# The last chunk's second branch: left and right halves in turn, or whole and then in two 256-column pieces

**Trace summary.** How to read it: one execution, slowest core, us unless ns; L and a number is a source line. 1 busy time by engine, 2 the same in 40 slices (tenths; PEclk the granted TensorE clock), 3 DMA queues, 4 the chain that set the end, 5 groups by cost and what they waited for, 6 DMA issues and landing times.

```text
span 406.0 us, 5313 instructions
## 1 busy us (share of the span) xinstructions
PE 400.9 (99%) x1851; PEld 333.3 (82%) x1851; DVE 228.4 (56%) x320; ACT 198.1 (49%) x265; POOL 20.3 (5%) x27
## 2 busy tenths in 40 slices
PE   8999999999999999999999999999999999999996
PEld 5888888888888888888888888888888888888885
DVE  4987574852748335582456815568066580666432
ACT  5876376523674145740466405763066720757044
POOL 0002000020000100010000200002000020000100
PEclk9999999999999999999999999999999999999999
DMA  7999865760757607494174832758335682440100
GB/s 278 416 401 415 336 208 181 245 247 1 228 187 261 204 0 265 148 291 174 38 264 138 307 131 69 241 169 293 107 112 198 204 298 66 151 163 0 53 0 26
DMA packets 23530, 76.24 MB, mean 188 GB/s; under 512 B 2976, under 2 KB 3744, under 8 KB 23520
## 3 DMA queue, kind: packets, MB, share of 16 engines
q1 hardware_dynamic: 21744, 71.45, 50.8%
q0 software_dynamic: 1200, 3.93, 2.6%
q10 hardware_dynamic: 576, 0.72, 0.5%
HBM read 73.99 MB, written 2.10 MB: 187 GB/s over the span
## 4 chain that ended last, share of the span: by engine, by line
PE 98%; DMA 1%; DVE 1%; ACT 0%; issue 0%; ACTq 0%
PE agg L583 26%; PE agg L584 26%; PE agg L585 25%; PE merged L669 3%; PE agg L618 3%; PE agg L628 3%; PE agg L623 3%; PE layer L656 2%; PE layer L657 2%; PE layer L660 2%; DMA x_raw<-x_units 1%; PE agg L600 0%; PE layer L688 0%; PE agg L604 0%; PE merged L677 0%; PE agg L609 0%
## 5 line engine op out<-in xcount | busy, mean ns | idle before, releaser
L583 PE MATMUL agg<-adj_hi,x_hi 128*128 128x512 f32 (+1 forms) x464 | 179.8, 388 | 0.0
L584 PE MATMUL agg<-adj_lo,x_hi 128*128 128x512 f32 (+1 forms) x464 | 178.8, 385 | 0.0
L585 PE MATMUL agg<-adj_hi,x_lo 128*128 128x512 f32 (+1 forms) x464 | 178.8, 385 | 0.0
L424 DVE TENSOR_TENSOR adj_lo<-adj_raw,adj_hi 128x1024 fp32r<-128x1024 f32 (+1 forms) x128 | 151.0, 1225 | 34.0 <-ACT adj_hi L273 32.9
L273 ACT ACTIVATE adj_hi<-adj_raw 128x1024 fp32r<-128x1024 f32 (+1 forms) x128 | 126.6, 1047 | 18.6 <-PE agg L585 12.2
L583 PEld LDWEIGHTS agg<-adj_hi,x_hi 128*128 128x128 f32 x464 | 87.2, 188 | 17.6 <-ACT agg L361 0.2
L585 PEld LDWEIGHTS agg<-adj_hi,x_lo 128*128 128x128 f32 x464 | 87.1, 188 | 17.6
L584 PEld LDWEIGHTS agg<-adj_lo,x_hi 128*128 128x128 f32 x464 | 87.2, 188 | 17.2
L431 DVE TENSOR_TENSOR h_lo<-agg,h_hi 128x512 fp32r<-128x512 f32 x15 | 10.4, 692 | 83.4 <-ACT h_hi L300 83.4
L300 ACT ACTIVATE h_hi<-agg 128x512 fp32r<-128x512 f32 x15 | 9.0, 599 | 95.0 <-PE agg L585 95.0
L438 DVE TENSOR_TENSOR h_lo<-h,h_hi 128x512 fp32r<-128x512 f32 x30 | 20.8, 693 | 37.4 <-ACT h L307 37.4
(11 more groups left out here) (87 smaller groups left out, 191.9 us busy)
## 6 DMA issues: line engine op xcount, KB each, us to landing
adj_raw<-adj_tiles SPq DMA_DIRECT2D x125, 512.0 KB, 4.5
x_raw<-x_units SPq DMA_DIRECT2D x15, 256.0 KB, 6.2
resid<-x POOLq DMA_DIRECT2D x8, 256.0 KB, 4.1
out<-normed POOLq DMA_DIRECT2D x7, 256.0 KB, 2.4
adj_raw<-adj_tiles SPq DMA_DIRECT2D x4, 256.0 KB, 5.7
adj_raw<-adj_tiles ACTq DMA_DIRECT2D x2, 256.0 KB, 4.8
w_raw<-w_in_out SPq DMA_DIRECT2D x1, 512.0 KB, 6.2
x_raw<-x_units ACTq DMA_DIRECT2D x1, 128.0 KB, 3.5
```

Of the source, the lines that this page charges most:

```text
L424: nc.vector.tensor_tensor(adj_lo[:, u % RING, start:], adj_raw[:, u % RING, start:], adj_hi[:, u % RING, start:].bitcast(F32), ALU.subtrac ...
L583: nc.tensor.matmul(agg[s][:, at], xh, ah, start=kt == 0, stop=False, skip_group_check=goes_on)
L584: nc.tensor.matmul(agg[s][:, at], xh, al, start=False, stop=False, skip_group_check=goes_on)
L585: mm = nc.tensor.matmul(agg[s][:, at], xl, ah, start=False, stop=stop, skip_group_check=goes_on)
```

**Timings so far.**

| | us |
|---|---|
| median of 3 runs | 407.65 (407.62 to 407.89) |
| the profiled execution's own time | 407.57 |
| its span | 406.0 |
| PE busy | 400.9 (99%) |
| DVE busy | 228.4 (56%) |
| ACT busy | 198.1 (49%) |

**Reference program.**

```python
# x: (4096, 128), x2: (4096, 128), adj: (4096, 4096), all float32
def _cxin_conv(x, a, eps, W, b):
    ax = a @ x
    h = ax + (1.0 + eps[0]) * ax
    for i in range(3):
        h = relu(h @ W[i].T + b[i])
    return h

out1 = _cxin_conv(x, adj, eps1, W1, b1)      # branch 0
out2 = _cxin_conv(x2, adj, eps2, W2, b2)     # branch 1
merged = concatenate((out1, out2), axis=1) @ Wm.T + bm
result = layernorm(x + merged)
```

**Patch.** Branch 1 of the last chunk is no longer cut into halves: all 512 columns are summed to the last product in their own bank. ScalarE then copies the columns in two pieces of 256, and both go through the three layers in plain fp32, the first piece with its ReLUs on ScalarE, the second on VectorE. The left half's copy, its layers between the products of the right half and the move of the right half to another bank are gone. The low rows' merge products now wait for piece 0, the high rows' for piece 1. At the end ScalarE takes the high rows' squares and deviation first and then the low rows' deviation; VectorE scales both low tiles after that, ScalarE both high tiles, and the high rows leave with one store of 128 KB where they left with two of 64 KB. `halves`, the table `branch` and the column arguments go away with this; in the other chunks the same instructions remain.

```diff
-        PIECES = [slice(2 * P, 3 * P), slice(3 * P, 4 * P)]
-        piece_bank = [layer[BR1_RIGHT], layer[BR0]]
+        PIECES = [LEFT, RIGHT]
+        piece_bank = [layer[BR1], layer[2]]
...
 
             sp.wait_ge(normed_ready, LAST * Q + Q // 2)
             sp.dma_start(out_rows[LAST][:, 0:Q // 2, :], normed[:, 0:Q // 2, :]).then_inc(stored_last, 16)
-            sp.wait_ge(normed_ready, LAST * Q + Q // 2 + 1)
-            sp.dma_start(out_rows[LAST][:, Q // 2:Q - 1, :], normed[:, Q // 2:Q - 1, :]).then_inc(stored_last, 16)
-            sp.wait_ge(stored_last, 3 * 16)
+            sp.wait_ge(stored_last, 2 * 16)
...
-            br0, left, right = halves(LAST)
-            split_agg(LAST, *br0)
-            relu(LAST, *br0, 0)
-            act.wait_ge(whole_done, 1)
-            nc.scalar.activation(agg[BR1_RIGHT][:, RIGHT], agg[BR1][:, RIGHT], ACT.Copy).then_inc(right_moved, 1)
-            relu(LAST, *br0, 1)
-            act.wait_ge(agg1_last_done[0], 1)
-            nc.scalar.activation(h[:, 1, LEFT], agg[BR1][:, LEFT], ACT.Copy).then_inc(left_ready, 1)
-            relu_whole(LAST, *br0, 2)
-            relu_whole(LAST, *left, 0)
+            split_agg(LAST, BR0)
+            relu(LAST, BR0, 0)
+            relu(LAST, BR0, 1)
+            relu_whole(LAST, BR0, 2)
             act.wait_ge(resid_ready, CHUNKS)
             act.wait_ge(y_ready, LAST)
             nc.scalar.activation(merged[:, 0, :, :], resid[:, 0:Q // 2, :], ACT.Copy).then_inc(low_seeded, 1)
-            relu_whole(LAST, *left, 1)
-            act.wait_ge(agg1_last_done[1], 1)
-            for at in PIECES:
-                nc.scalar.activation(h[:, 1, at], agg[BR1_RIGHT][:, at], ACT.Copy).then_inc(right_ready, 1)
-            relu_whole(LAST, *left, 2)
+            act.wait_ge(agg1_last_done, 1)
+            for i, at in enumerate(PIECES):
+                nc.scalar.activation(h[:, 1, at], agg[BR1][:, at], ACT.Copy).then_inc(piece_copied[i], 1)
             for l in range(LAYERS):
-                relu_piece(1, l)
+                relu_piece(0, l)
             act.wait_ge(stored, 16 * LAST)
-            deviation(slice(0, Q // 2), LAST * Q + Q // 2)
             for i in range(Q // 2):
                 act.wait_ge(high_done[i], 1)
                 nc.scalar.activation(square[:, i, :], high_bank[i], ACT.Square, scale=D ** -0.5,
                                      accum_out=high_var[:, i:i + 1]).then_inc(var_ready, 1)
             act.wait_ge(var_ready, Q // 2)
             nc.scalar.activation(std[:, Q // 2:], high_var, ACT.Sqrt, bias=LN_EPS).then_inc(std_ready, 1)
-            act.wait_ge(rstd_ready, CHUNKS + 1)
-            nc.scalar.activation(normed[:, Q - 1, :], high_bank[1], ACT.Copy, scale=rstd[:, Q - 1:]
-                                 ).then_inc(last_normed, 1)
-            act.wait_ge(last_normed, 1)
-            act.dma_start(out_rows[LAST][:, Q - 1:, :], normed[:, Q - 1:, :]).then_inc(stored_last, 16)
+            deviation(slice(0, Q // 2), LAST * Q + Q // 2)
+            act.wait_ge(rstd_ready, CHUNKS)
+            for i in range(Q // 2):
+                nc.scalar.activation(normed[:, Q // 2 + i, :], high_bank[i], ACT.Copy,
+                                     scale=rstd[:, Q // 2 + i:Q // 2 + i + 1]).then_inc(last_normed, 1)
+            act.wait_ge(last_normed, Q // 2)
+            act.dma_start(out_rows[LAST][:, Q // 2:, :], normed[:, Q // 2:, :]).then_inc(stored_last, 16)
...
-            br0, left, right = halves(LAST)
             low, high = slice(0, Q // 2), slice(Q // 2, Q)
-            split_agg(LAST, *br0)
-            split_layer(LAST, *br0, 0)
-            split_layer(LAST, *br0, 1)
+            split_agg(LAST, BR0)
+            split_layer(LAST, BR0, 0)
+            split_layer(LAST, BR0, 1)
             centre_merge_weights()
             seed_high()
-            relu_piece(0, 0)
-            relu_piece(0, 1)
+            for l in range(LAYERS):
+                relu_piece(1, l)
             dve.wait_ge(merge_done, CHUNKS)
             for q in range(low.start, low.stop):
                 nc.vector.bn_stats(stats[:, q, :], merged[:, 0, q, :]).then_inc(stats_ready, 1)
-            relu_piece(0, 2)
             dve.wait_ge(stats_ready, LAST * Q + low.stop)
             aggregate_stats(low)
             dve.wait_ge(std_ready, CHUNKS)
+            nc.vector.reciprocal(rstd[:, high], std[:, high]).then_inc(rstd_ready, 1)
+            dve.wait_ge(std_ready, CHUNKS + 1)
             nc.vector.reciprocal(rstd[:, low], std[:, low]).then_inc(rstd_ready, 1)
-            dve.wait_ge(rstd_ready, CHUNKS)
+            dve.wait_ge(rstd_ready, CHUNKS + 1)
             for q in range(low.start, low.stop):
                 nc.vector.tensor_scalar(normed[:, q, :], merged[:, 0, q, :], mean_var[:, q, 0:1], rstd[:, q:q + 1],
                                         ALU.subtract, ALU.mult).then_inc(normed_ready, 1)
-            dve.wait_ge(std_ready, CHUNKS + 1)
-            nc.vector.reciprocal(rstd[:, high], std[:, high]).then_inc(rstd_ready, 1)
-            dve.wait_ge(rstd_ready, CHUNKS + 1)
-            nc.vector.tensor_scalar(normed[:, Q // 2, :], high_bank[0], rstd[:, Q // 2:Q // 2 + 1], None, ALU.mult
-                                    ).then_inc(normed_ready, 1)
...
-            def whole_layer(s, at, l):
-                b = branch[s]
-                nc.tensor.matmul(layer_bank(LAST, s, l)[:, at], w_raw[:, b * LAYERS + l, :], h[:, b, at],
-                                 start=True, stop=True).then_inc(layer_done[s], 1)
 
             def run_pieces(l):
                 for i in range(2):
-                    pe.wait_ge(*((right_ready, i + 1) if l == 0 else (piece_ready[i], l)))
+                    pe.wait_ge(*((piece_copied[i], 1) if l == 0 else (piece_ready[i], l)))
                     nc.tensor.matmul(piece_bank[i][:, PIECES[i]], w_raw[:, LAYERS + l, :], h[:, 1, PIECES[i]],
                                      start=True, stop=True).then_inc(piece_done[i], 1)
...
-            br0, left, right = halves(LAST)
             tail = range((GROUPS - AHEAD) * GU, UNITS)
             for u in tail:
                 pe.wait_ge(adj_lo_ready, LAST * UNITS + u + 1)
-                mm = multiply(*br0, [u])
+                mm = multiply(BR0, [u])
             mm.then_inc(agg0_done, 1)
-            multiply(BR1, WHOLE, tail[:2])
-            run_layer(LAST, *br0, 0)
-            multiply(BR1, WHOLE, tail[2:4], moved_after=True).then_inc(whole_done, 1)
-            run_layer(LAST, *br0, 1)
-            pe.wait_ge(right_moved, 1)
-            multiply(*left, tail[4:]).then_inc(agg1_last_done[0], 1)
-            run_layer(LAST, *br0, 2)
-            multiply(*right, tail[4:5], ks=[0])
-            pe.wait_ge(left_ready, 1)
-            whole_layer(*left, 0)
-            multiply(*right, tail[4:5], ks=[1])
-            multiply(*right, tail[5:6])
-            pe.wait_ge(h_ready[BR1], LAST * LAYERS + 1)
-            whole_layer(*left, 1)
-            multiply(*right, tail[6:]).then_inc(agg1_last_done[1], 1)
+            for l in range(LAYERS):
+                multiply(BR1, tail[2 * l:2 * l + 2])
+                run_layer(LAST, BR0, l)
+            multiply(BR1, tail[2 * LAYERS:]).then_inc(agg1_last_done, 1)
 
             low = [merged[:, 0, q, :] for q in range(Q // 2)]
             pe.wait_ge(h_ready[BR0], CHUNKS * LAYERS)
             pe.wait_ge(w_merge_ready, 1)
             pe.wait_ge(low_seeded, 1)
-            pe.wait_ge(h_ready[BR1], LAST * LAYERS + 2)
-            whole_layer(*left, 2)
-            run_pieces(0)
             for q in range(Q // 2):
                 add_branch(low[q], BR0, q)
+            run_pieces(0)
+            pe.wait_ge(high_seeded, Q // 2)
+            add_branch(high_bank[0], BR0, Q // 2)
             run_pieces(1)
-            pe.wait_ge(h_ready[BR1], CHUNKS * LAYERS)
+            add_branch(high_bank[1], BR0, Q // 2 + 1)
+            run_pieces(2)
+            pe.wait_ge(piece_ready[0], LAYERS)
             for q in range(Q // 2):
                 mm = add_branch(low[q], BR1, q)
             mm.then_inc(merge_done, 1)
-            run_pieces(2)
-            pe.wait_ge(high_seeded, Q // 2)
+            pe.wait_ge(piece_ready[1], LAYERS)
             for i in range(Q // 2):
-                add_branch(high_bank[i], BR0, Q // 2 + i)
-            for i in range(Q // 2):
-                pe.wait_ge(piece_ready[i], LAYERS)
-                add_branch(high_bank[i], BR1_RIGHT, Q // 2 + i).then_inc(high_done[i], 1)
+                add_branch(high_bank[i], BR1, Q // 2 + i).then_inc(high_done[i], 1)
```

More of the change, by code:

```diff
@@ L50, in gnn_resnorm_kernel @@
     LEFT, RIGHT = slice(0, C // 2), slice(C // 2, C)
-    BR0, BR1, BR1_RIGHT = range(3)
-    branch = [0, 1, 1]
+    BR0, BR1 = range(2)
     rows = "(c m q) d -> c m q d"
@@ L137, in gnn_resnorm_kernel @@
         low_seeded = sem("low_seeded")
[L138 to L141, removed]
+        piece_copied = sems("piece_copied", 2)
         piece_done = sems("piece_done", 2)
```

(112 more changed lines are left out.)

**After the run.** The kernel needs nearly the same time, 0.19% more.

The changed kernel takes 408.40 us (median, 408.10 to 408.94), the kernel before 407.66 beside it (407.27 to 408.06). The ratio is 1.0019, with a 95% interval of 1.0013 to 1.0026: slower, by about 0.74 us. The interval is 0.53 to 1.06 us. Half of the 0.74, 0.37 us, was forecast.

The account below looks back on a forecast made before the run. TensorE was taken to bound the kernel up to branch 1's last product, a chain of latencies the end behind it. The terms -1.20 + 1.03 + 0.54 gave about +0.37 us: 408.0 us, range 407.4 to 408.6.

Parts of the forecast that it names:

- Ahead of the last product: TensorE's stream up to branch 1's last product: without the left half's two layers and small costs, 1.20 us come back.
- The rounds: Layers behind the copy: a 256-column layer takes 0.60 us, its ReLU 0.47, two handoffs about 0.05 each: 1.17 per layer.
- The whole stretch from the copy's start to the second high merge product: Behind branch 1's last product: wider pieces take 4.63 us instead of 3.60, adding 1.03 and leaving 0.17 us gained.
- The finish: Deviations and scalings at the end: the new order issues the last store at 404.20 instead of 403.83, adding 0.54 us.
- The store: Behind the last store's issue: the other stores still overlap this one, so its landing adds nothing either way.
- The way to slower: Layer rounds: both pieces wait on each other in TensorE's fixed order, 0.2 us more each, 408.6 us; slower had chance 0.15.
- the 0.2% that was held likeliest: Whole kernel's time: no change beyond 0.2%, given chance 0.78, against 0.07 for faster and 0.15 for slower.

**Why the prediction had the size half right.**

**The main cause.** With branch 1 kept whole, all 512 columns have to go through copy, layers and merge behind its last product, in two pieces of 256 columns, where before only the right half in two pieces of 128 and the left half's third layer did. That costs twice. First, the copy starts 1.22 us earlier, but from there to the merge product that finishes the last rows it takes 5.03 us instead of 3.60: 0.21 us are lost. Second, the low and the high rows now arrive almost together, and the finish (deviations, scalings, last store's issue) takes 2.14 us instead of 1.63: 0.51 more. Together this is 0.72 us, and from the issue to the end of the span another 0.09, against 0.74 us measured.

The two halves of the change do not simply add up. Counted from the last product that both kernels issue alike to the last store's issue, it is 12.99 us before. With branch 1 whole and the old finish put back (three stores, low rows first) it is 14.07: the wide pieces cost 1.08, and the new finish gives 0.36 back. With the new finish alone in the kernel before it is 13.48: the new finish costs 0.49, and the wide pieces then only 0.23 more. So 1.08 is the price of the wide pieces beside the old finish, not beside any. Other orders of the finish were not run.

That width costs latency was tried by itself: with pieces of 128 columns in the changed kernel, half of the columns' layers left out, the stretch from the copy to the second high merge product fell from 5.03 to 3.94 us. The time was 407.58 us, which can't be told from the kernel before.

**Ahead of the last product: right.** The prediction took out two plain layer products of the left half of 0.43 us each and the cost of half-width products, and had the copy 1.20 us earlier. It was 1.22 by the two traces, counted from a layer product of branch 0 ahead of it: 2 x 0.43, and about 0.3 for 24 pairs of half-width products at 2 x 0.12 us against 0.227 for a whole one.

**The rounds: right mechanism, 0.40 us too small.** This step missed most, and it is nearly all of what the sum lacked. A round is one layer of one piece: product, ReLU and the two handoffs between the engines. The prediction took 0.60 us for a 256-column layer product and 1.17 for a round; the rounds took 1.26 and 1.27. The 0.60 was read from the product's own row, at 398.40 in the trace before. That product's weight load had started at 398.29, behind a product still in flight, so the row left out 0.11 us; the ReLU started at 399.04, 0.75 after the load. In a round the load waits together with its product: in the trace after both rows start at 398.15, when the copy is done, and the ReLU starts at 398.89, 0.74 later. Three rounds make 0.27 us of this. Another 0.11 came from the same mistake at the end: the prediction gave the moment at which the last merge product may begin (402.03) and compared it with a row start (402.20), but the product's row starts 0.11 behind its load (402.63 and 402.74 after). The remaining 0.02 is rounding in the copy and the second piece. The Trainium skill, page Perfetto Trace Analysis, section Tensor Engine Instruction (MATMUL, LD_WEIGHTS), says that TensorE can pull a weight load ahead of matmuls in flight and that the profile's end of a TensorE instruction is estimated. The trace agrees on the load: it starts at 398.29, while a product that started at 398.28 and took 0.28 us is in flight. The estimated end can be left out by counting from the load to the waiting engine's start, 0.74 us.

The whole stretch from the copy's start to the second high merge product grew by 1.43 us, where 1.03 was summed: 0.11 in the copy (398.60 to 398.93 before, 397.71 to 398.15 after), 0.42 up to the second piece's first ReLU (0.75 to 1.17), 0.67 in its next two rounds (1.89 to 2.56), 0.11 in its last ReLU (0.37 to 0.48), and 0.12 in the merge, where both high products now wait for the second piece.

**The finish: 0.54 forecast, 0.51 measured.** The prediction put the low rows' deviation 0.18 us behind the high rows' and then two scalings, 0.73 us together, on VectorE. The two deviations came 0.06 apart, the high rows' deviation came 0.06 later behind its merge product than summed, and the rest took 0.03 more, so two misses of about 0.1 cancel. What the prediction did not say is that the order was not free. Before, the low rows' statistics started 1.33 us ahead of the high rows' first square (401.07 and 402.40), while the high rows were still in their last layer; the low rows' scalings came behind it, at 402.51. After, the statistics start 0.31 ahead (402.69 and 403.00). The old order needs that lead: behind the second high merge product it takes 1.63 us with it and 2.51 without. The new order takes 2.13 us with the lead and 2.14 without. So no order that was run gives the wide pieces the 1.63 us of before; the new one loses less.

**The store: nearly right.** It was forecast to add nothing. From the last issue to the end of the span it is 2.17 us with a last store of 64 KB and 2.26 with one of 128 KB. The size need not be the reason: the last store is also on another queue, and the low rows' store of 128 KB on that same queue took 1.7 us to land before and 1.9 after. The Trainium skill, page DMA: Bandwidth & Descriptors, section Anatomy of one DMA — SWDGE (gpsimd) path, gives a fixed part of about 2.0 us and 436 GB/s for the bytes, measured on another path of issue; an estimate by it is 0.15 us for 64 KB more, and the traces show 0.09.

**The way to slower: wrong mechanism.** The prediction named pieces waiting for each other in TensorE's order as the strongest way to slower, 0.2 us a round. Rounds were 0.1 longer than summed, but not for that: with branch 0's two merge products moved out from between them, the rounds stayed at 1.26 and 1.27 us, and TensorE loaded nothing for 0.5 us ahead of each. That kernel's median was 408.67 us, 0.27 above the changed kernel's, and its trace does not explain this difference.

The sum was +0.37 us and the outcome +0.74, inside the range of 407.4 to 408.6 us. At 0.19%, with an interval of 0.13 to 0.26%, it is inside the 0.2% that was held likeliest by luck as much as by the sum.

**What to carry to other kernels.**

Work that runs between other products costs its busy time, and the same work behind the last product costs its whole latency: two layers of 256 columns cost 0.43 us each in the stream, and a round of 256 columns behind it 1.26. When a round is summed, count from the weight load to the start of the engine that waits, for in a round the load waits with its product (0.74 us here, against 0.60 on the product's own row in the stream). An order of finish is good only for the arrival times it was made for: the same reordering cost 0.49 us with the halves and pieces of 128 columns and saved 0.36 with the whole branch and pieces of 256.

**What the runs showed of the hardware.**

In a dependent chain a plain fp32 layer product took 0.74 us from load to the ReLU's start at 256 columns and 0.53 at 128: half the columns save only 0.21 us of latency. On ScalarE the ReLU took 0.47 and 0.37, on VectorE 0.48 and 0.35. So a round of 128 columns takes 0.95 us where one of 256 takes 1.26, and not half.
